# An attention unit's first items computed together, a written table of steps for the second unit, and router constants kept on chip

## The chip, the cores and the metric

The kernel runs on the 8 cores of one Trainium2 chip. Each core has five engines that run their own instruction streams and meet at semaphores: TensorE (PE in the profile) for matrix products, VectorE (DVE), ScalarE (ACT) and GpSimd (POOL) for element-wise work, and SyncE (SP), which here only issues DMA transfers. The cores don't talk to each other. The metric is the device time of the slowest core, in microseconds.

## The reference

A macaron block on x of shape 4 x 1024 x 128, in fp32. `ffn` is a mixture of 64 experts of width 64 with a shared expert; each token takes 8 experts, chosen in 4 of 8 groups. `attn` has 16 heads of width 64 with rotary positions.

```python
x = x + 0.5 * ffn(layernorm(x))
x = x + attn(layernorm(x))
x = x + 0.5 * ffn(layernorm(x))

# ffn: scores = sigmoid(x @ gate_w.T); choice by scores + gate_bias; weights from scores, scaled by 2.5
# y = sum_e cw[:, e] * ((silu(x @ Wg[e]) * (x @ Wu[e])) @ Wd[e]) + shared expert
# attn: q, k = rope(q), rope(k); softmax(q k^T / 8) v; @ out_w + out_b
```

## The kernel before

Two cores share one batch entry. Each runs the first expert stage on all 1024 tokens (it needs them for keys and values), then attention for its own 512 queries, then the second expert stage on its 512 tokens. Products are made in a reduced fp32 format with operands split in a high and a low half: ScalarE copies the high half, VectorE or GpSimd subtracts for the low half, and three products (high-high, low-high, high-low) stand for one exact product.

**Expert stage** (`ffn_stage`, L99). Experts go in 32 pairs. At the head: normalising on VectorE (L60 to L87, the eight operations of L82), transposes on TensorE, high and low halves of x (L330, L405), router products (L577 to L579), scores, choice of experts on VectorE (L444 to L491). SyncE's queue begins, in both expert stages, with the loads of the router weights `gate_w`, its bias, the shared expert's weights and a 64-wide table `twice` (L220 to L223), and only then the expert pairs (L230). GpSimd waits for the first three (`const_in` 48, L268), splits the router weights (L269, L271), then the shared expert's (L272, L274), then the first five pairs' low halves (L279, first stage only), and then waits for the routing weights. TensorE waits for the router split at L572. ScalarE splits five pairs' high halves (L323) and then copies the first hidden blocks (L367, L369).

**Attention stage** (`attention_stage`, L672). Eight units of two heads. A unit has three items (L623): its queries, and its keys in two halves. Of unit 0, an item is made in plain and in row-exchanged form by `first_project` (L1199), and VectorE does all of its rotary work from PSUM (`first_item`, L1122). For later units an item passes through `project` (TensorE), `raw_rows` (ScalarE), an exchange of rows by four DMA transfers (`swap`), `sin_term` (GpSimd), `cos_term` and `add_terms` (VectorE), `high_part` (ScalarE) and `low_part` (VectorE). The values are projected in 16 groups (`project_values`), copied by ScalarE (`values_out`). Eight products of scores (`max_scores`) and their reductions (`pair_max`, L1085) give the row maxima, `negate` (L1094) their negative, `turn_max` transposes these, `row` copies them, and each `scores` product adds them with a fourth product (L1290). Then come the exponentials (`exps`), the products with the values, sums and denominators.

The order on each engine is written out by hand as a loop over steps g from -9 on: step g works on key block g mod 8 of unit g div 8. Tables say which step does what. The items of unit U start at steps 8U - 16, 8U - 14 and 8U - 11 (`ITEM_AT`), so those of unit 1 at -8, -6 and -3, and later parts follow after 1, 3, 4 and 5 steps (L627). The eight maxima of unit U stand in steps 8U - 9 to 8U - 2. In unit 0 two of the three items are made ahead of the loop, the third in step -9, since its PSUM banks are those of the first two (L690, L691). `turn_max(0)` runs seven identity products first (L1260), each in two passes. `widen` (L982) spreads the value bias for a product with the output weights (`value_bias`, step 1).

```python
ITEM_AT = [-16, -14, -11]
V_AT = {-9: 1, -8: 1, -7: 2, -6: 1, -5: 2, -4: 2, -3: 2, -2: 1}
item_ps = [proj[:], turned[:], turned[:]]
exchanged_ps = [st[:, 0, :], st[:, 1, :], proj[:]]
```

## Time and profile before

| | us |
|---|---|
| times of three runs | 511.27, 524.87, 526.01 (median 524.87) |
| the profiled execution | 509.97 |
| its span on the slowest core (core 3) | 508.2 |
| spans of all cores | 501.6 to 508.2 |
| busy on core 3: TensorE, VectorE, ScalarE, GpSimd | 475.7, 364.7, 290.2, 263.3 |
| first expert stage, attention, second expert stage begin at about | 0, 173, 413 |

A row of a timeline names the start and length of an instruction (or of several alike, with their count), the engine, the line of the kernel, and the tiles written and read; square brackets hold the idle time of the engine ahead of it and what ended it. The expert stages' tiles are called `ffn_...`, those of attention `attn_...`, and `arena` is memory shared by the stages. The granted clock (PEclk) is the share of TensorE's full 2.4 GHz that it was given in a stretch: 0.50 is 1.2 GHz. Products run overlapped, so their durations are longer than the distance from one start to the next, which is what they cost.

### The profile page before, as it was taken

To read this page: it belongs to the slowest core of one execution; us is meant where nothing else is said; L and a number is where in the kernel's file an instruction comes from. 1 tells how busy PE (TensorE), PEld (TensorE's weight loads), DVE (VectorE), ACT (ScalarE), POOL (GpSimd) and SP (SyncE) were. 2 spreads that over 40 slices of the span, in tenths; PEclk is the share of its full clock that TensorE was granted. 3 is DMA by queue.
4 is the path that set the end of the run, shared out by engine and by line. 5 is a ranking of instruction groups with operands and counts; after the bars stand their busy time and mean duration, and the time that the engine had idled before them with its cause. 6 is when DMAs were issued, how large, how long until landed. Compare 5 with 4: busy or idle time off the path is not lost. (4 is left out here: it accounts for less than half of the span.)

```text
span 508.2 us, 7354 instructions; the slowest of 8 cores (501.6 to 508.2 us)
## 1 busy us (share of the span) xinstructions
PE 475.7 (94%) x2324; PEld 311.4 (61%) x2324; DVE 364.7 (72%) x611; ACT 290.2 (57%) x473; POOL 263.3 (52%) x191
## 2 busy tenths in 40 slices
PE   3998999999999789999999999999999978999995
PEld 3875788888888655644444444444345466768883
DVE  5578887777777687978787878887851276388663
ACT  2794566666665455646555555555443327877762
POOL 1439766666664422257665656657380301376663
PEclk9998999999999999999999999999999988999999
DMA  5208366667437101202121212111110017295510
GB/s 162 78 20 190 97 146 172 174 172 184 124 110 227 28 0 41 53 22 52 25 71 31 65 37 59 42 43 42 23 21 1 21 44 213 69 287 145 149 43 21
DMA packets 30646, 44.53 MB, mean 88 GB/s; under 512 B 9168, under 2 KB 20560, under 8 KB 30480
## 3 DMA queue, kind: packets, MB, share of 16 engines
q1 hardware_dynamic: 30608, 44.06, 33.7%
q8 instruction: 19, 0.31, 0.3%
q14 instruction: 19, 0.16, 0.1%
HBM read 37.83 MB, written 0.68 MB: 76 GB/s over the span
## 5 line engine op out<-in xcount | busy, mean ns | idle before, releaser
L292 POOL TENSOR_TENSOR ffn_h_lo<-ffn_h,ffn_h_hi 128x512 fp32r<-128x512 f32 x62 | 80.7, 1301 | 61.5 <-ACT ffn_h_hi L353 61.3
L962 ACT ACTIVATE arena<-attn_st 128x1024 f32<-128x1024 f32 x64 | 65.6, 1024 | 57.9 <-PE attn_st L1290 57.9
L1085 DVE TENSOR_REDUCE attn_mx<-attn_max 128x2 f32<-128x1024 f32 x60 | 73.1, 1219 | 31.9 <-PE attn_max L1253 31.8
L520 PE MATMUL ffn_bank<-ffn_x_hi,ffn_w_hi 128*128 128x512 f32 x192 | 77.2, 402 | 2.3 <-ACT arena L369 2.3
L521 PE MATMUL ffn_bank<-ffn_x_hi,w_lo 128*128 128x512 f32 x192 | 76.6, 399 | 0.0
L522 PE MATMUL ffn_bank<-ffn_x_lo,ffn_w_hi 128*128 128x512 f32 x192 | 75.5, 393 | 0.0
L437 DVE TENSOR_TENSOR ffn_sgc<-ffn_bank,ffn_cw_wide 128x512 f32<-128x512 f32 x72 | 49.7, 690 | 31.8 <-ACT ffn_bank L379 30.2
L379 ACT ACTIVATE ffn_bank<-ffn_bank 128x512 f32<-128x512 f32 x72 | 41.9, 582 | 49.6 <-PE ffn_bank L522 49.4
L353 ACT ACTIVATE ffn_h_hi<-ffn_h 128x512 fp32r<-128x512 f32 x96 | 60.2, 627 | 16.6 <-DVE ffn_h L440 11.3
L1300 PE MATMUL attn_o_ps<-arena,attn_vp 128*64 128x512 f32 x256 | 69.0, 618 | 0.1
L880 POOL TENSOR_TENSOR arena<-arena 128x1024 f32<-128x1024 f32 x22 | 58.4, 2652 | 9.2 <-ACT arena L962 8.7
L440 DVE TENSOR_TENSOR ffn_h<-ffn_sgc,ffn_bank 128x512 f32<-128x512 f32 x80 | 55.0, 687 | 2.7
L869 POOL TENSOR_TENSOR arena<-arena 128x512 f32<-128x512 f32 x21 | 33.2, 1583 | 23.0 <-DMA arena<-arena 22.9
L520 PE MATMUL ffn_bank<-ffn_h_hi,ffn_w_hi 128*128 128x512 f32 x96 | 39.4, 410 | 5.2 <-POOL ffn_h_lo L292 3.5
L520 PEld LDWEIGHTS ffn_bank<-ffn_x_hi,ffn_w_hi 128*128 128x128 f32 x192 | 36.6, 190 | 11.1 <-issue 2.7
L522 PEld LDWEIGHTS ffn_bank<-ffn_x_lo,ffn_w_hi 128*128 128x128 f32 x192 | 36.9, 192 | 8.8
L521 PEld LDWEIGHTS ffn_bank<-ffn_x_hi,w_lo 128*128 128x128 f32 x192 | 36.6, 191 | 8.0
L279 POOL TENSOR_TENSOR w_lo<-ffn_raw,ffn_w_hi 128x384 fp32r<-128x384 f32 x32 | 33.6, 1057 | 13.3 <-ACT ffn_w_hi L323 13.3
L877 POOL TENSOR_TENSOR arena<-arena 128x1024 f32<-128x1024 f32 x8 | 19.1, 2382 | 40.6 <-PE attn_misc L1312 36.2
L286 POOL TENSOR_TENSOR arena<-arena 128x512 f32<-128x512 f32 x19 | 26.2, 1396 | 24.5 <-DVE ffn_tmp L491 24.5
L521 PE MATMUL ffn_bank<-ffn_h_hi,w_lo 128*128 128x512 f32 x96 | 38.5, 401 | 0.0
L522 PE MATMUL ffn_bank<-ffn_h_lo,ffn_w_hi 128*128 128x512 f32 x96 | 38.0, 396 | 0.0
(231 smaller groups left out, 863.1 us busy)
## 6 DMA issues: line engine op xcount, KB each, us to landing
ffn_cw_wide<-routing SPq DMA_DIRECT2D x72, 256.0 KB, 4.3
ffn_raw<-in_w_pairs SPq DMA_DIRECT2D x64, 192.0 KB, 6.4
arena<-arena SPq DMA_DIRECT2D x84, 64.0 KB, 2.0
attn_rden<-softmax_sums SPq DMA_DIRECT2D x14, 128.0 KB, 3.1
arena<-in_rope SPq DMA_DIRECT2D x1, 1024.0 KB, 9.3
attn_w_raw<-in_w_kq SPq DMA_DIRECT2D x7, 128.0 KB, 2.9
x_sb<-in_x SPq DMA_DIRECT2D x2, 256.0 KB, 3.9
arena<-in_w_v SPq DMA_DIRECT2D x1, 512.0 KB, 9.1
```

Of the source, the lines that this page charges most:

```text
L292: nc.gpsimd.tensor_tensor(h_lo[:, i % H_RING, :], h[:, i % H_RING, :], h_hi[:, i % H_RING, :].bitcast(F32), ALU.subtract).then_inc(lo_done, 1)
L353: nc.scalar.activation(h_hi[:, i % H_RING, :], src, ACT.Copy).then_inc(hi_done, 1)
L379: nc.scalar.activation(dst, gate_ps[k % 2][:], ACT.Silu).then_inc(silu_done, 1)
L437: nc.vector.tensor_tensor(sgc[:, b, :], silu, factor, ALU.mult).then_inc(t_done, 1)
L440: nc.vector.tensor_tensor(h[:, i % H_RING, :], sgc[:, b, :], up_ps[b][:], ALU.mult).then_inc(h_done, 1)
L520: nc.tensor.matmul(out, hi, mov_hi, start=first, stop=False, **kw)
L521: nc.tensor.matmul(out, lo, mov_hi, start=False, stop=False, **kw)
L522: return nc.tensor.matmul(out, hi, mov_lo, start=False, stop=last, **kw)
L880: nc.gpsimd.tensor_tensor(acc_p[:], acc_p[:], slot(U, kb), ALU.add).then_inc(sum_pool, 1)
L962: nc.scalar.activation(p[:, g % RING, :, :], st[:], ACT.Exp, scale=HD ** -0.5).then_inc(exp_done, 1)
L1085: nc.vector.tensor_reduce(mx[:, qt, :, kh], max_out(U, n)[:], AX.X, ALU.max).then_inc(max_read, 1)
L1300: last = nc.tensor.matmul(o_ps[i * HD:(i + 1) * HD, :], vp[:, kb, at:at + HD], p[:, g % RING, i, :], start=(kb == 0), stop=(kb == KB - 1))
```

## The change

1. The split router weights, the router bias and the table `twice` are allocated once for the whole kernel. The second expert stage neither loads nor splits them.
2. GpSimd splits the shared expert's weights, in both expert stages, only after VectorE has written the low halves of x. The last of the five early low splits of pairs (first stage) moves behind the wait for the routing weights.
3. All three items of unit 0 are projected ahead of the value groups; the third uses the two banks of the maxima. Maxima of unit 0 alternate between the score banks and those, the other way round. Low halves come in the order 2, 0, 1, between the first maxima.
4. Unit 1's items get a table of their own (`SECOND`), a few steps later; unit 2's items start at 1, 3, 5 instead of 0, 2, 5. The maxima of unit 1 stand in steps 1 to 6 (two in 3 and in 5), those of unit 2 in steps 8 to 14 (two in 11).
5. The seven identity products ahead of unit 0's turn are gone. The first three score products of step 0 are issued ahead of the turn; only the fourth waits for the row.
6. `widen` moves from step 0 to -4, the bias product from step 1 to 0, and the value groups' table changes.

```diff
@@ ffn_stage
+            if first_stage:
                 sp.dma_start(gate_w[:], dram["gate_w"]).then_inc(const_in, 16)
                 sp.dma_start(gate_bias[:], dram["gate_bias"].partition_broadcast(P)).then_inc(const_in, 16)
-            sp.dma_start(sh_raw[:], dram["w_shared"]).then_inc(const_in, 16)
-            sp.dma_start(twice[:], dram["twice"]).then_inc(twice_in, 16)
+            sp.dma_start(sh_raw[:], dram["w_shared"]).then_inc(shared_in, 16)
+            if first_stage:
+                sp.dma_start(twice[:], dram["twice"]).then_inc(twice_in, 16)
...
-            pool.wait_ge(const_in, 48)
+            if first_stage:
+                pool.wait_ge(const_in, 32)
                 nc.gpsimd.tensor_copy(gw_hi[:], gate_w[:]).then_inc(gw_split, 1)
...
+            pool.wait_ge(shared_in, 16)
+            pool.wait_ge(xt_evac, subs)
             nc.gpsimd.tensor_copy(sh_hi[:], sh_raw[:]).then_inc(shared_split, 1)
...
-            for n in range(split_before):
+            for n in range(split_before - 1):
                 split_low(n)
             pool.wait_ge(cw_ready, subs)
+            split_low(split_before - 1)
...
-            pe.wait_ge(gw_split, 2)
+            if first_stage:
+                pe.wait_ge(gw_split, 2)
@@ attention
+EARLY_ITEMS = {2: [1, 3, 5]}
+EARLY_PAIRS = {1: {1: 1, 2: 1, 3: 2, 4: 1, 5: 2, 6: 1}, 2: {8: 1, 9: 1, 10: 1, 11: 2, 12: 1, 13: 1, 14: 1}}
+SECOND = {"project": [-6, -3, 0], "raw": [-5, -2, 1], "term": [-2, -1, 2], "cos": [-1, 0, 2], "add": [-1, 0, 3],
+          "high": [-1, 0, 3], "low": [0, 1, 4]}
+WIDEN_AT = -4
-V_AT = {-9: 1, -8: 1, -7: 2, -6: 1, -5: 2, -4: 2, -3: 2, -2: 1}
+V_AT = {-9: 2, -8: 2, -7: 2, -6: 1, -5: 2, -4: 1, -3: 1, -2: 1}
-BIAS_AT = 1
+BIAS_AT = 0
-        item_ps = [proj[:], turned[:], turned[:]]
-        exchanged_ps = [st[:, 0, :], st[:, 1, :], proj[:]]
+        item_ps = [proj[:], turned[:], max_ps[:, 0, :]]
+        exchanged_ps = [st[:, 0, :], st[:, 1, :], max_ps[:, 1, :]]
-            return st if U == 0 and n % 2 else max_ps
+            return st if U == 0 and n % 2 == 0 else max_ps
@@ ScalarE: high halves of unit 0
+            high_part(0, 0)
             for v in range(2):
                 values_out(v)
-            high_part(0, 0)
-            for v in range(2, 4):
+            high_part(0, 1)
+            for v in range(2, V_BEFORE):
                 values_out(v)
+            high_part(0, 2)
@@ VectorE
-            for j in range(2):
+            for j in range(ITEMS):
                 first_item(j)
...
+                for pair in pairs_at(g)[:-1]:
+                    pair_max(*pair)
...
+                for pair in pairs_at(g)[-1:]:
+                    pair_max(*pair)
+                if g == FIRST:
+                    low_part(0, 2)
+                    low_part(0, 0)
+                if g == FIRST + 2:
+                    low_part(0, 1)
@@ TensorE: waits of unit 0's maxima, and the turn
                 if at == 0:
-                    pe.wait_ge(xt_evac, KH)
+                    pe.wait_ge(first_sin, 2)
                 if at == 1:
-                    pe.wait_ge(first_sin, 2)
+                    pe.wait_ge(first_sin, ITEMS)
+                    pe.wait_ge(lo_done, 1)
...
-                if U == 0:
-                    pe.wait_ge(v_act, V_GROUPS - 1)
-                    keep_busy(nc, o_ps, ident, WARM_SCORES)
                 pe.wait_ge(neg_done, U + 1)
@@ TensorE: the loop
-            first_project(0)
-            first_project(1)
+            for j in range(ITEMS):
+                first_project(j)
             for v in range(V_BEFORE):
                 project_values(v)
             for g in range(FIRST, LAST):
+                if main_at(g) is not None and g > 0:
+                    scores_open(g)
                 if main_at(g) is not None:
-                    scores(g)
+                    scores_close(g)
+                if g == TURN_AT:
+                    scores_open(0)
                 if unit_at(g, TURN_AT) is not None:
                     turn_max(unit_at(g, TURN_AT))
...
+                for pair in pairs_at(g)[1:]:
+                    max_scores(*pair)
```

`scores_open(g)` is the old `scores(g)` up to its third pair of products, `scores_close(g)` the fourth with its wait for the row.

## Rows read from the trace of the kernel before

**Rows 1.** The cores: us from first to last instruction, mean granted TensorE clock

```profile
core 1: 505.7 us, clock 0.981
...
core 3: 508.2 us, clock 0.988
```

**Rows 2.** Timeline, PE, core 3, 182 to 233: start us, us, engine, line, operation [idle]

```profile
182.55 0.40 PE L1228 MATMUL attn_o_ps<-attn_k_hi,attn_x_hi 128*128 128x512 f32 x1
...
182.78 0.39 PE L1229 MATMUL attn_o_ps<-attn_k_hi,attn_x_lo 128*128 128x512 f32 x1
...
191.81 0.47 PE L1195 MATMUL attn_proj<-attn_x_hi,attn_w_hi 128*128 128x512 f32 x1 [1.28 <-DVE attn_turned L1055]
...
199.45 0.51 PE L1253 MATMUL attn_st<-attn_k_hi,attn_q_hi 64*128 64x512 f32 x2
...
201.48 0.50 PE L1253 MATMUL attn_max<-attn_k_hi,attn_q_hi 64*128 64x512 f32 x2
...
205.44 1.72 PE L96 MATMUL attn_o_ps<-ident 128*128 128x128 f32 x14
...
214.04 2.05 PE L1237 MATMUL attn_misc<-arena,attn_oc 128*128 128x128 f32 x16
...
221.65 0.50 PE L1282 MATMUL attn_st<-attn_q_hi,attn_k_hi 64*128 64x512 f32 x2
...
224.02 0.50 PE L1282 MATMUL attn_st<-attn_q_hi,attn_k_hi 64*128 64x512 f32 x2
...
227.28 0.50 PE L1282 MATMUL attn_st<-attn_q_hi,attn_k_hi 64*128 64x512 f32 x2
...
232.83 0.50 PE L1282 MATMUL attn_st<-attn_q_hi,attn_k_hi 64*128 64x512 f32 x2
```

**Rows 3.** The same timeline, DVE

```profile
181.37 0.75 DVE L1049 SCALAR_TENSOR_TENSOR arena<-attn_st,attn_qk_bias,arena 128x512 f32<-128x512 f32 x1
...
183.50 0.74 DVE L1049 SCALAR_TENSOR_TENSOR arena<-attn_st,attn_qk_bias,arena 128x512 f32<-128x512 f32 x1
...
207.32 0.17 DVE L1094 TENSOR_REDUCE attn_neg<-attn_mx 128x8 f32<-128x16 f32 x1
```

**Rows 4.** The costliest groups: busy us, mean ns of one | idle before, releaser

```profile
L1085 DVE TENSOR_REDUCE attn_mx<-attn_max 128x2 f32<-128x1024 f32 x60 | 73.1, 1219 | 31.9 <-PE attn_max L1253 31.8
```

**Rows 5.** The timeline of the first unit, ACT

```profile
194.45 0.69 ACT L949 ACTIVATE arena<-attn_proj,attn_qk_bias 128x512 f32<-128x512 f32 x1
...
208.24 0.60 ACT L968 ACTIVATE attn_neg_row<-attn_misc 128x512 fp32r<-128x512 f32 x1 [1.45 <-PE attn_misc L1266]
```

**Rows 6.** The same timeline, POOL

```profile
199.09 1.28 POOL L869 TENSOR_TENSOR arena<-arena 128x512 f32<-128x512 f32 x1 [1.85 <-DMA arena<-arena]
```

**Rows 7.** The chain that ended last, second expert stage: start us, us, what

```profile
416.35 0.43 SPq L230
```

**Rows 8.** Timeline, PE, core 3, second expert stage

```profile
427.87 0.76 PE L520 MATMUL ffn_bank<-ffn_x_hi,ffn_w_hi 128*128 128x512 f32 x1 [2.29 <-ACT arena L369]
...
443.36 0.50 PE L550 MATMUL ffn_bank<-ffn_cw,ffn_select 128*128 128x512 f32 x1 [0.26 <-DVE ffn_h L433]
```

**Rows 9.** The same timeline, core 1

```profile
426.85 0.47 PE L520 MATMUL ffn_bank<-ffn_x_hi,ffn_w_hi 128*128 128x512 f32 x1 [1.34 <-ACT arena L369]
...
440.85 0.50 PE L550 MATMUL ffn_bank<-ffn_cw,ffn_select 128*128 128x512 f32 x1 [0.26 <-DVE ffn_h L433]
```

**Rows 10.** Stretches, core 3: busy us (count) of each engine, PEclk, DMA share, GB/s

```profile
428.00:430.00 2.00, 2.00 (x5) 1.61 (x6) 1.88 (x14) 1.18 (x3) 0.00 (x0) 0.50 0.56 199
```

**Rows 11.** Timeline, DVE, normalising: first expert stage and attention

```profile
9.59 3.22 DVE L82 TENSOR_SCALAR arena<-x_sb,ffn_scores,ffn_stat 128x128 f32<-128x128 f32 x8
...
177.08 2.14 DVE L82 TENSOR_SCALAR attn_o_t<-x_sb,attn_o_t,attn_stat 128x128 f32<-128x128 f32 x8
```

**Rows 12.** Timeline, POOL, first expert stage, low splits of weights

```profile
15.84 5.29 POOL L279 TENSOR_TENSOR w_lo<-ffn_raw,ffn_w_hi 128x384 fp32r<-128x384 f32 x5 [3.36 <-ACT ffn_w_hi L323]
```

**Rows 13.** Granted TensorE clock in 40 equal slices of 12.7 us, tenths

```profile
PEclk9998999999999999999999999999999988999999
```

124 lines of the change are left out of this document (63 added, 61 removed).

## The prediction

> **What bounds the kernel now.** I read the cores first [rows 1]: the time is that of core 3, 508.2 us of span, and what lies around the span makes it 509.97 us (1.8 us more). Core 1 is 2.5 us shorter. Next the stretches of 20 us, for the places where TensorE isn't full: in both expert stages and in the steady attention units it is busy all the time, so only the heads of the three stages have something to give. The timeline of TensorE around the first unit shows the largest one [rows 2]. A step of the steady loop opens every 2.37 us, or 3.26 us with a projection in it (221.65, 224.02, 227.28). Ahead of step 0 the engine waits: 1.28 us at 191.81 for VectorE's third item, and 1.72 us of identity products at 205.44, which compute nothing and only fill a wait. VectorE's timeline gives the reason [rows 3]: the negated maxima stand at 207.32, and everything of step 0 follows them.
>
> **The attention head, new order.** Removed: 14 records of identity products. Moved: the third item of unit 0 is computed with the first two, ahead of the value products, in two banks of the maxima. Added: two waits of small reach (the first maximum in those banks waits for the third item's sine term and first low half). I walk the new queues with old durations.
>
> TensorE has done the first two items at 182.55 in either order. From there a product of 128x512 costs 0.23 us (182.55 to 182.78) [rows 2]. Between two maxima of this phase with six products lie 2.03 us (199.45 to 201.48), so a maximum costs 2.03 - 6 x 0.233 = 0.63 us. Up to the eighth maximum and the last value group the new order has 6 (third item) + 48 (16 value groups) + 6 (two projections of unit 1) = 60 products and 8 maxima: 14.0 + 5.0 = 19.0 us, so 201.6 if it never waits. I find one wait that counts. VectorE needs 2.13 us for a first item (181.37 to 183.50) [rows 3], so the third ends at 181.4 + 6.4 = 187.8; then a reduction (1.2 us [rows 4]) and the low half of the third item come before the second maximum may start, near 189.6. TensorE, done with six value groups by 188.8, waits 0.8 us. Later VectorE needs 1.2 us a maximum while TensorE needs 2.0, so it keeps up. The eighth maximum is at TensorE near 200.6, its reduction ends near 202.1, and the negation stands at 202.4 instead of 207.3.
>
> The three score products that need no maximum are issued before the turn, inside this wait. ScalarE's widening of the value bias, which stood just ahead of the first exponential, goes to step -4, where ScalarE waits for value products anyway. Turn (5.55 us from 227.28 to 232.83 for two steps, less 2 x 2.37: 0.8 us [rows 2]), copy of the row (0.60 us [rows 5]) and the closing product end at 204.2. The third projection of unit 1 (0.9 us) and the bias product (2.0 us, row 214.04 of [rows 2]), now in step 0, put step 1 at 207.0.
>
> Steps 1 to 7 hold 7 x 2.37 = 16.6 us with one maximum each, one more maximum (0.3), three projections at 0.89 (2.7) and the turn of unit 1 (0.7): 20.3 us. Step 8 would open at 227.3; it opened at 232.83 [rows 2] with one maximum of unit 2 already done, which makes 232.5. Without waits the gain is 5.2 us. But unit 1's eight maxima now fall in steps 1 to 6, on one pair of banks, so each waits for the reduction before. VectorE has in these steps eight reductions (9.1 to 9.8 us), seven cosine, sum or low-half operations (4.2), the two bias sums (1.4) and the first softmax sum (1.2): 16 to 16.7 us against TensorE's 17.5, in an order in which they often wait for each other. On SyncE's queue the exchanges of unit 1 move with their steps and only the loads of later units' weights stand behind them, needed from step 1 on. The exchange of rows from the raw copy to the sine term takes 4.0 us (195.14 to 199.09, [rows 5, 6]); the second one therefore gives its term at 207.1 and its high half at 208.4, where the first maximum of unit 1 would start at 208.0: 0.45 us lost. At the maxima of steps 3, 4 and 6 I find 0.6, 0.2 and 0.2, at the turn 0.1, and 0.3 where two maxima stand in one step: together 1.9. Attention gives 5.2 - 1.9 = 3.4 us. The bounds: 5.2 if VectorE hides everything, and about 0.3 if in each of the two doubled steps a whole reduction and maximum lie open (2 x 1.55 us more). From step 8 on the order is the old one, and TensorE is full, so nothing is absorbed.
>
> **Second expert stage.** Removed: three loads at the head of SyncE's queue, two small operations on GpSimd, and TensorE's wait for them. The chain that ended last runs through this queue, the router loads and behind them the pair loads from 416.35 [rows 7], then ScalarE's splits, which wait for them, and TensorE behind ScalarE. Only the shared load stays ahead (under 0.5 us), so the pair loads start some 2.3 us earlier. ScalarE's own work then sets the pace, as on core 1: TensorE's wait for the copy is 2.29 us on core 3 and 1.34 us on core 1 [rows 8, 9]. The gain is 0.95 us on core 3, none on core 1. The shared split, alone on GpSimd but now behind the low half of x, ends by my walk 0.2 us after its first product stood; that product lies ahead of TensorE's wait for ScalarE, which covers it. Without that cover it costs 0.2 us. On core 3 the wait is followed by a granted clock of 0.50, the 1.2 GHz level [rows 10]: from its end to the next wait pass 15.49 us against 14.00 on core 1 [rows 8, 9]. If the shorter wait keeps the 2.4 GHz level, 1.49 us more come back. I leave that out, since the level differs by core, and keep it as upper bound: 2.4 us. Then core 1 (505.7) would set the time, so no more than 2.5 us of it count.
>
> **First expert stage.** The shared split goes behind the low halves of x. On core 3 it lies now beside VectorE's normalising: eight such operations take 3.22 us, and in attention, with GpSimd idle, 2.14 [rows 11]. So 1.08 us at most. But the fifth low split of weights is moved behind the routing wait, ahead of GpSimd's products (a row of 1.06 us by 5.29 for five [rows 12]). I take 0.5 us; bounds 1.1 and, if that split lies open, -0.6.
>
> A rule bears on this: the Trainium skill (GPSIMD Engine Reference, section 1, Specifications) says that GpSimd shares its SBUF interfaces with VectorE and that they collide with VectorE instructions of two SBUF inputs. The normalising operation here has one tensor input and two per-partition scalars and is slower all the same, so by the rule alone this term would be near zero and the sum 0.5 us smaller.
>
> **Sum.** 3.4 + 0.95 + 0.5 = 4.9 us, so core 3 at 503.3 and the profiled execution at 505.1 instead of 509.97. The three times shown are 511.27, 524.87 and 526.01; the profiled execution belongs with the lowest, and the median lies 14.9 us above it. The heads that change are the same there, so the median becomes 524.87 - 5.0 = 519.9 us. A median that falls with the lower time would be 505 to 506.
>
> **Rivals.**
> VectorE becomes the bound of steps 1 to 7: for it, 16.7 us of its work against 17.5 and single banks; against it, much of that work can run while scores and values do. The gain in attention falls to 0.3, the total to 1.8: 523.1. Chance 0.17.
> Everything lies well: 5.2 + 2.4 + 1.1 = 8.7 us, 516.2, and a little more passes 2% (10.5 us). Chance 0.1, of which 0.05 is over 2%.
> The loads and splits outside attention change nothing, since another core sets the time: 3.4 us, 521.5. This is inside the forecast's range and its chance.
> The other side: TensorE's clock falls in the head. In the second expert stage a wait of 2.29 us after a stretch of thinner work was followed by clock 0.50 [rows 8, 10]. The new head has waits of 0.8 and 0.6 us and no identity products over the last one. At half clock a product costs 0.2 us more, so 25 products eat the whole gain, and all 60 with their maxima would cost some 14 us: 524.87 + 9 = 534. Against it: with a wait of 1.28 us in the same place [rows 2] the clock stayed at its upper level (tenths 9 in the slices of the head, against 8 near 420 [rows 13]). Chance of a time slower than before by over 2% 0.05, slower at all 0.1. The Trainium skill (TensorE: Matmul & The Clock Gate, section Why this matters for your kernels) advises against idle gaps between bursts of products, since the clock then drops; that speaks against taking the filler out, and this trace agrees only for the longer wait at 427.87.
>
> **Numbers.** Forecast (3 to 7 us less, 518 to 522 on the median) 0.63; VectorE bound 0.17; all well 0.1; clock 0.1. The range takes in the VectorE case and, at the lower end, a median that falls with the lower of the times shown: 503 to 523.5. About 2% is what a measurement of this kernel can tell from no change: faster 0.07, within 0.88, slower 0.05.
>
> **What would show it.** Right: the negation 5 us earlier against the first item's start, one wait of 0.8 us before the second maximum, step 8 some 3.4 us earlier, TensorE's wait for the copy near 1.3 us on core 3, VectorE's eight normalising operations near 2.2 us in the first stage. Wrong: waits of TensorE for the reduction of more than 0.6 us in steps 1 to 6, a granted clock of 0.5 between items and step 8, or the products of GpSimd over a microsecond later in the first stage. A time beside another group of runs than I take it with would make the prediction wrong without touching a step.

## The result and the profile after

The median is 508.07 us over 20 runs of the changed kernel, beside 510.08 over 20 of the one before. In some runs of either kernel the cores of one half of the chip are slower and the time is some per cent longer, and every ratio and every mean over runs below leaves these out. The ratio is 0.997, with a 95% interval of 0.9956 to 0.9983. So the change gives 0.3%, some 1.5 us (0.9 to 2.2), where the prediction had 4.9 to 5.0. It is a real gain, and under 2%.

The numbers of this section are of one profiled execution (508.67 us, slowest core 6); I say where a value is a mean over its eight cores. The cores after [rows 1]:

```profile
core 1: 505.5 us, clock 0.977
...
core 3: 505.5 us, clock 0.990
...
core 6: 506.8 us, clock 0.984
```

TensorE's timeline of the first unit, core 6, the counterpart of [rows 2] (L1278 is the maximum, L1303 opens the scores of a step, L1316 closes them with the maxima's row, L1288 turns the maxima):

```profile
180.42 0.47 PE L1237 MATMUL attn_proj<-attn_x_hi,attn_w_hi 128*128 128x512 f32 x1
...
190.43 0.50 PE L1278 MATMUL attn_max<-attn_k_hi,attn_q_hi 64*128 64x512 f32 x2 [0.45 <-DVE attn_k_lo L1102]
...
203.21 0.50 PE L1303 MATMUL attn_st<-attn_q_hi,attn_k_hi 64*128 64x512 f32 x2
...
204.10 0.66 PE L1288 MATMUL attn_misc<-ident,attn_neg 128*128 128x128 f32 x4
205.53 0.49 PE L1316 MATMUL attn_st<-attn_neg_row,attn_one_row 64*128 64x512 f32 x2 [0.78 <-ACT attn_neg_row L994]
...
208.63 0.50 PE L1303 MATMUL attn_st<-attn_q_hi,attn_k_hi 64*128 64x512 f32 x2
...
211.02 0.50 PE L1278 MATMUL attn_max<-attn_k_hi,attn_q_hi 64*128 64x512 f32 x2 [1.20 <-ACT attn_k_hi L966]
...
221.30 0.50 PE L1278 MATMUL attn_max<-attn_k_hi,attn_q_hi 64*128 64x512 f32 x2 [0.48 <-DVE attn_mx L1108]
...
227.92 0.50 PE L1278 MATMUL attn_max<-attn_k_hi,attn_q_hi 64*128 64x512 f32 x2 [0.39 <-DVE attn_mx L1108]
...
230.93 0.66 PE L1288 MATMUL attn_misc<-ident,attn_neg 128*128 128x128 f32 x4 [0.36 <-DVE attn_neg L1117]
...
247.34 0.50 PE L1278 MATMUL attn_max<-attn_k_hi,attn_q_hi 64*128 64x512 f32 x2 [0.39 <-DVE attn_mx L1108]
```

VectorE on the same core, for [rows 3]:

```profile
182.10 0.75 DVE L1072 SCALAR_TENSOR_TENSOR arena<-attn_st,attn_qk_bias,arena 128x512 f32<-128x512 f32 x1
...
184.23 0.74 DVE L1072 SCALAR_TENSOR_TENSOR arena<-attn_st,attn_qk_bias,arena 128x512 f32<-128x512 f32 x1
...
186.35 0.74 DVE L1072 SCALAR_TENSOR_TENSOR arena<-attn_max,attn_qk_bias,arena 128x512 f32<-128x512 f32 x1
...
203.68 0.17 DVE L1117 TENSOR_REDUCE attn_neg<-attn_mx 128x8 f32<-128x16 f32 x1
```

I count from the first product of the stage, 180.42. The negation starts 23.3 us behind it, against 27.6 in [rows 3] (207.32 - 179.69): 4.4 us earlier. Step 1 opens 28.2 us behind it. And then the gain melts: TensorE waits 1.20, 0.48, 0.39 and 0.36 us in steps 1 to 7, and 0.39 us once more in step 12 (the row at 247.34). The first of these waits goes back over ScalarE's high half, VectorE's sum and GpSimd's sine term to the exchange of rows. The second exchange of unit 1, read from the timelines of ScalarE, SyncE's queue and GpSimd, for [rows 5, 6]:

```profile
202.48 0.68 ACT L975 ACTIVATE arena<-attn_proj,attn_qk_bias 128x512 f32<-128x512 f32 x1
```

```profile
203.19 0.51 SPq L849 DMA_DIRECT2D arena<-arena  x1
203.74 0.59 SPq L850 DMA_DIRECT2D arena<-arena  x1
204.37 0.59 SPq L849 DMA_DIRECT2D arena<-arena  x1
205.01 1.78 SPq L850 DMA_DIRECT2D arena<-arena  x1
```

```profile
208.26 1.28 POOL L895 TENSOR_TENSOR arena<-arena 128x512 f32<-128x512 f32 x1 [5.22 <-DMA arena<-arena]
```

From the end of the raw copy (203.16) to the sine term pass 5.1 us, where [rows 5, 6] had 4.0; the fourth issue takes 1.78 us, where the second and third take 0.59.

The second expert stage on core 3, for [rows 8, 10]: its wait for ScalarE's copy, the next wait, and the clock behind the first.

```profile
426.37 0.48 PE L529 MATMUL ffn_bank<-ffn_x_hi,ffn_w_hi 128*128 128x512 f32 x1 [1.06 <-ACT arena L377]
440.38 0.50 PE L559 MATMUL ffn_bank<-ffn_cw,ffn_select 128*128 128x512 f32 x1 [0.27 <-DVE ffn_h L442]
```

```profile
428.00:430.00 2.00, 2.00 (x11) 1.00 0.00 0
```

The wait is 1.06 us instead of 2.29, the clock is at its 2.4 GHz level, and from one wait to the next pass 14.01 us instead of 15.49. This stage, from its first product to the end of the span, takes 92.7 us on core 3, against 94.6 before: the first wait ends 0.7 us earlier, 1.5 us come back with the clock, and 0.3 us are lost again behind that.

The first expert stage holds what I had not looked for. TensorE's timeline and stretches on core 6, where the third route product waits for VectorE:

```profile
41.30 0.50 PE L559 MATMUL ffn_bank<-ffn_cw,ffn_select 128*128 128x512 f32 x1 [1.38 <-DVE ffn_h L442]
43.34 0.77 PE L529 MATMUL ffn_bank<-ffn_h_hi,ffn_w_hi 128*128 128x512 f32 x1 [0.61 <-DVE ffn_h_lo L425]
45.71 0.77 PE L529 MATMUL ffn_bank<-ffn_h_hi,ffn_w_hi 128*128 128x512 f32 x1 [0.32 <-DVE ffn_h_lo L425]
```

```profile
42.00:44.00 2.00, 1.39 (x6) 0.78 0.96 264
44.00:46.00 2.00, 1.68 (x5) 0.50 1.00 229
46.00:48.00 2.00, 2.00 (x6) 0.50 1.07 227
48.00:50.00 2.00, 2.00 (x6) 0.52 0.97 224
```

(Columns as in [rows 10], TensorE alone: busy us and count, clock, DMA share, GB/s.) Behind the wait of 1.38 us the granted clock is 0.50, the 1.2 GHz level, until 50 us. Cores 0, 1, 2 and 4 fall too, 3, 5 and 7 don't, though all eight wait 1.29 to 1.39 us there. In the kernel before, four cores waited 1.38 to 1.40 us and four 0.94; the clock fell on cores 1 and 5 of the first four and on core 3 of the second. Core 6 was one of those that waited 0.94 us, and it stayed at 1.00:

```profile
38.92 0.50 PE L550 MATMUL ffn_bank<-ffn_cw,ffn_select 128*128 128x512 f32 x1 [0.94 <-DVE ffn_h L433]
```

### The profile page after: what moved, and what is told of

Read it like the earlier page. It is cut to its first block and busy times, and to the rows that moved or that the text cites. A ratio compares the mean times of both kernels' runs of the same rounds, so it can differ in the third digit from the quotient of the medians.

```text
span 506.8 us, 7330 instructions; the slowest of 8 cores (501.0 to 506.8 us)
## 1 busy us (share of the span) xinstructions
PE 476.4 (94%) x2310; PEld 310.7 (61%) x2310; DVE 362.6 (72%) x611; ACT 290.2 (57%) x473; POOL 260.9 (51%) x189
## 5 line engine op out<-in xcount | busy, mean ns | idle before, releaser
L895 POOL TENSOR_TENSOR arena<-arena 128x512 f32<-128x512 f32 x21 | 32.2, 1531 | 29.5 <-DMA arena<-arena 29.4
L1303 PEld LDWEIGHTS attn_st<-attn_q_hi,attn_k_hi 64*128 64x128 f32 x128 | 11.9, 183 | 41.4 <-issue 20.8
```

## The experiments

One table first. "Ratio" is to the kernel before on the same chip, with its interval. "Mean core" is the mean span over the eight cores and all these runs. The other columns are means over the eight cores of the profiled execution, in us: step 8 and the end of attention counted from its first product; the first expert stage from VectorE's first normalising operation to that product; the second from its first product to the end (slowest core in brackets).

| kernel | ratio | mean core | step 8 | end | first stage | second stage |
|---|---|---|---|---|---|---|
| before | 1 | 505.3 | 53.0 | 233.9 | 168.5 | 93.1 (94.6) |
| changed | 0.997 (0.9956 to 0.9983) | 503.9 | 52.0 | 233.4 | 169.2 | 92.8 (93.5) |
| attn_only | 0.9985 (0.9967 to 1.0004) | 504.3 | 51.6 | 232.9 | 168.8 | 93.4 (96.5) |
| ffn_only | 0.9967 (0.9951 to 0.9982) | 504.8 | 53.0 | 233.9 | 169.2 | 92.7 (93.5) |
| early_exchange | 0.9958 (0.994 to 0.9977) | 503.3 | 51.4 | 232.7 | 169.0 | 92.5 (93.2) |
| two_issues | 0.9954 (0.9935 to 0.9973) | 503.6 | 51.1 | 232.4 | 169.6 | 92.8 (94.1) |
| half_reduce | 0.9926 (0.9903 to 0.995) | 501.9 | 50.5 | 231.2 | 168.6 | 92.6 (93.6) |
| both | 0.9908 (0.9882 to 0.9935) | 501.5 | 50.2 | 231.0 | 168.8 | 92.9 (93.6) |
| spread_dve | 0.9996 (0.9977 to 1.0015) | 505.5 | 52.1 | 234.9 | 168.9 | 92.5 (93.4) |
| best | 0.9975 (0.9957 to 0.9993) | 505.1 | 51.7 | 234.6 | 169.5 | 92.6 (93.9) |
| no_filler | 1.0049 (1.0026 to 1.0071) | 506.8 | 54.6 | 235.0 | 168.2 | 92.9 (94.6) |
| fifth_early | 0.9962 (0.9943 to 0.9981) | 503.7 | 51.8 | 233.1 | 168.8 | 92.6 (93.3) |
| shared_early | 0.9972 (0.9952 to 0.9992) | 504.3 | 51.5 | 232.9 | 170.0 | 92.8 (93.6) |
| early_fifth | 0.9943 (0.9924 to 0.9963) | 503.0 | 51.3 | 232.5 | 168.7 | 92.7 (93.5) |
| pool_order_before | 0.9945 (0.9928 to 0.9963) | 503.9 | 51.6 | 232.8 | 168.4 | 92.7 (93.5) |
| hold_clock | 0.9935 (0.9914 to 0.9956) | 503.3 | 51.3 | 232.6 | 168.9 | 93.2 (93.6) |
| hold_early | 0.9925 (0.9898 to 0.9951) | 502.6 | 50.5 | 231.7 | 168.9 | 92.8 (94.0) |
| hold_early_fifth | 0.9916 (0.9893 to 0.9938) | 502.4 | 50.6 | 231.9 | 168.8 | 92.8 (93.7) |

The runs were made in five groups, and the kernel before isn't equally fast in all of them: its mean time is 509.2 us beside the changed kernel, 509.7 beside the four runs from early_exchange to both, 509.9 beside attn_only, ffn_only, spread_dve and best, 509.6 beside no_filler, fifth_early, shared_early and early_fifth, and 510.4 beside pool_order_before and the three with hold in their name. If that is the chips', the ratios take it out; if it is scatter, it is in them. So two ratios from different groups are told apart only where more than 0.2% lies between them.

The same attention stage stands in six of these kernels (changed, attn_only, fifth_early, shared_early, pool_order_before, hold_clock); its end lies between 232.6 and 233.4 and is 232.95 on the mean. So the attention edit gives 0.9 us against 233.9. Most of the scatter goes with one thing in the traces: on 27 of these 48 cores the second exchange of unit 1 takes 3.9 to 4.1 us, and the stage ends at 232.5; on the other 21 it takes 4.5 to 5.2 us, and the stage ends at 233.5.

### The halves of the change

attn_only is the kernel before with the new attention stage, ffn_only the changed kernel with the old one (the functions are exchanged whole).

> The kernel before with the attention stage of the changed kernel; both expert stages as before. Theory A+B (the attention head gives 4.2 us at the turn and step 1, of which the late exchange and the reductions on one pair of banks take all but 0.5 back; the expert stages give nothing to the slowest core): the attention stage ends 0.5 us earlier after its first product, as in the changed kernel, and the time is 0.5 to 1.5 us under that of before, the same as with the whole change. Rival (the expert stages give most of the measured 1.5 us): no difference to before, under 0.5 us.

> The changed kernel with the attention stage of before (identity products and old order). My prediction had 1.4 us for the two expert stages. The trace of the changed kernel says 0 for the first one (VectorE's normalising faster by up to 1.1 us, but the attention stage starts no earlier) and 0.3 us on the mean core, 1.9 us on core 3, for the second. Theory (another core sets the time): 0 to 0.7 us under before. Rival (the prediction's terms hold and are hidden in the whole change by something else): 1.4 us or more under before.

Attention alone lowers the mean core by 1.0 us, and the slowest core of a run, on the mean over runs, by as much (508.1 to 507.2). The expert stages alone lower the mean core by 0.5 us, but the slowest by 1.7 (508.1 to 506.4): with the loads 4 of 24 cores take 94.6 to 96.5 us for the second stage (before, attn_only, no_filler), and without them none of 120 takes over 94.1. The time is that of the slowest core, so this half gives as much as the other or more; the whole change isn't faster by its ratio than this half alone (0.997 beside 0.9967), though in another group. "0 to 0.7" was too low, and the rival, "1.4 or more", was right in size but not in mechanism, as the runs on the first stage show.

### The late exchange: early_exchange and two_issues

```diff
-SECOND = {"project": [-6, -3, 0], "raw": [-5, -2, 1],
+SECOND = {"project": [-6, -4, 0], "raw": [-5, -3, 1],
```

> Base: the changed kernel. The second item of unit 1 is projected at step -4 instead of -3 and its raw copy and exchange are at step -3 instead of -2; all else stays. Theory A (the late exchange: its sine term comes 5.1 us after the raw copy, and the first maximum of unit 1 waits for it): TensorE's wait of 1.2 us before that maximum vanishes on every core, step 2 opens near 31.7 us after the first product of the attention stage instead of 32.0 to 33.0, and the whole second of it is kept at step 8, so the kernel is about 1 us shorter. Theory B (VectorE's queue with its reductions on one pair of banks sets the pace of steps 1 to 7): step 2 opens earlier by the same, but the waits for the reductions in steps 3 to 7 grow by as much, step 8 moves by less than 0.3 us and the time by nothing.

```diff
                 for first in range(0, P, 2 * PAIR_ROWS):
                     ...
+                    if (U, j) == (1, 1) and first:
+                        continue
...
-                pool.wait_ge(swapped[b], 16 * 4 * (n // 2 + 1))
+                pool.wait_ge(swapped[b], 16 * 4 * (n // 2 + 1) - (32 if b else 0))
```

> Base: the changed kernel. The exchange of the second item of unit 1 has two of its four transfers left out (half of the rows are not exchanged; the sine term waits for two only). If SyncE's issues are what makes this exchange long (four issues take 3.6 us, the last alone 1.4 to 1.8 on cores 1, 3, 4 and 6), the sine term starts 1.2 us or more earlier, TensorE's wait before the first maximum of unit 1 falls under 0.2 us and step 2 opens near 31.9 us on every core. If the transfers themselves or their completion take the time, the sine term moves by less than 0.3 us and the wait stays at 0.8 to 1.2.

With the earlier exchange, core 4 (its PE timeline):

```profile
207.47 0.49 PE L1278 MATMUL attn_max<-attn_k_hi,attn_q_hi 64*128 64x512 f32 x2 [0.20 <-ACT attn_k_hi L966]
...
217.77 0.50 PE L1278 MATMUL attn_max<-attn_k_hi,attn_q_hi 64*128 64x512 f32 x2 [0.48 <-DVE attn_mx L1108]
...
224.38 0.50 PE L1278 MATMUL attn_max<-attn_k_hi,attn_q_hi 64*128 64x512 f32 x2 [0.39 <-DVE attn_mx L1108]
...
227.75 0.66 PE L1288 MATMUL attn_misc<-ident,attn_neg 128*128 128x128 f32 x4 [0.73 <-DVE attn_neg L1117]
```

The wait of 1.20 is 0.20, and the three behind it are the same or longer. Step 2 opens at 32.0 on the mean (32.6 in the changed kernel), step 8 and the end are 0.6 and 0.7 us earlier. The four kernels that have this edit and the maxima in their old places, with the reduction whole (early_exchange, early_fifth, hold_early, hold_early_fifth), end at 232.2 on the mean, 0.8 us before the six without; the mean core is 0.7 us shorter in each of the three pairs that differ by this edit alone. Compared at an equal length of the exchange the gain is 0.9 us on the cores where it takes 3.9 to 4.1 us (231.6 against 232.5) and 0.8 on the others (232.6 against 233.5). So theory A's loss is real and near its 1 us, but the wait ahead of the first maximum isn't all of it: in hold_clock that wait is 0.20 us on every core, and hold_early still ends 0.9 us before it.

With two issues fewer, step 2 opens at 31.7, but the mean core gains only 0.3 us; the sine term comes 2.7 us after the raw copy on six cores and 3.9 and 4.3 us on the other two. SyncE's four issues are on this path. In the changed kernel's second exchange the fourth is long (1.42 to 1.84 us) on six cores and 0.57 to 0.59 on cores 0 and 5, the two where the first maximum of unit 1 waits 0.20 us and no more; in hold_clock no core has a long one. In early_exchange the second issue is long on two cores (1.52 and 1.54), and on five others the exchange takes 5.3 to 5.9 us though all its issues are short. Why an issue or a transfer is long stays open.

### The reductions: half_reduce and both

```diff
-nc.vector.tensor_reduce(mx[:, qt, :, kh], max_out(U, n)[:], AX.X, ALU.max)
+nc.vector.tensor_reduce(mx[:, qt, :, kh], max_out(U, n)[:, :, 0:BANK // 2] if U in (1, 2) else max_out(U, n)[:], AX.X, ALU.max)
```

> Base: the changed kernel. In units 1 and 2 the reduction takes the maximum over 256 of 512 columns, so half of the scores are left out of the running maximum. The reduction falls from 1.2 us to about 0.65. Theory A: the exchange is as late as before, step 2 opens at 32.0 to 33.0 us, step 8 is at most 0.3 us earlier. Theory B: the waits for the reduction (0.3 at step 3, 0.48 at step 4, 0.39 at step 6, 0.36 at the turn of unit 1, 0.39 at step 12) shrink to under 0.1 each, step 8 opens about 1.5 us earlier and step 16 about 2 us; the kernel is 1.5 to 2 us shorter.

> Base: the changed kernel with both edits, the earlier exchange and the reduction over half the columns in units 1 and 2. If the two losses are separate they add: steps 1 to 8 take 20.3 to 20.8 us, the work alone, instead of 22.9 to 24.4, step 8 opens near 49 us after the first product, and the kernel is about 3 us shorter than the changed one. If A and B are one loss seen twice (the engine meets the same queue at the next place), the result equals the better of the two alone.

In half_reduce the reduction of units 1 and 2 takes 0.69 us, and of TensorE's four waits on core 6 two are left, of which the one at the turn grew from 0.36 to 0.87 us:

```profile
208.50 0.49 PE L1278 MATMUL attn_max<-attn_k_hi,attn_q_hi 64*128 64x512 f32 x2 [0.20 <-ACT attn_k_hi L966]
227.49 0.66 PE L1288 MATMUL attn_misc<-ident,attn_neg 128*128 128x128 f32 x4 [0.87 <-DVE attn_neg L1117]
```

Step 8 opens 1.5 us and the stage ends 2.2 us earlier than in the changed kernel's profiled execution, as theory B had it; against the mean of the six (51.6 and 232.95) it is 1.1 and 1.8, and the mean core is 2.0 us shorter. Theory B's "under 0.1 each" holds for the maxima on this core and not for the turn. Between steps 12 and 16, where unit 2's maxima stand doubled, 11.7 us pass instead of 12.2. Both edits together give 1.5 us at step 8 and 2.0 at the end against the mean of the six, 2.5 on the mean core, where 3 were expected: they add only in part. Steps 1 to 8 then take 21.9 us, not 20.3 to 20.8. What is left, 1.6 us over the work, is chiefly the turn of unit 1, which waits 0.6 to 1.2 us on the eight cores: it stands behind the negation, and this behind VectorE's last reduction, a low half and a cosine product that takes 1.83 us on core 2 of both, with GpSimd's softmax sums beside it (DVE and POOL):

```profile
223.91 1.83 DVE L1087 TENSOR_TENSOR attn_turned<-arena 128x512 f32<-128x512 f32 x1
```

```profile
222.80 5.15 POOL L906 TENSOR_TENSOR arena<-arena 128x1024 f32<-128x1024 f32 x2
```

### Other places for the maxima: spread_dve and best

```diff
-EARLY_PAIRS = {1: {1: 1, 2: 1, 3: 2, 4: 1, 5: 2, 6: 1}, 2: {8: 1, 9: 1, 10: 1, 11: 2, 12: 1, 13: 1, 14: 1}}
+EARLY_PAIRS = {1: [(1, 0), (1, 2), (2, 1), (3, 1), (4, 0), (5, 0), (5, 2), (6, 0)],
+               2: [(8, 0), (8, 2), (9, 1), (10, 1), (11, 0), (12, 0), (13, 0), (14, 0)]}
...
+                if g in (6, 14):
+                    pair_max(*pairs_at(g)[-1])
+                    negate(g // KB + 1)
```

(A pair is step and slot: 0 behind the scores, 1 behind the values, 2 behind a projection.)

> The changed kernel with the maxima of units 1 and 2 placed so that at least two other pieces of a step (scores, values, a projection: each about 1 us) lie between one maximum and the next, but for one pair, and with VectorE's reduction ahead of the cosine product and the sums in those steps. Nothing is left out. Theory B (maxima too close on one pair of banks, each waiting 1.2 us of reduction): the waits 0.48, 0.39, 0.36 and 0.39 shrink to one of about 0.4, step 8 opens 0.8 us earlier and the end of the stage comes 1.3 us earlier than in the changed kernel. Rival (VectorE's sum of work is too much whatever the places): no gain, step 8 within 0.3 us of the changed kernel.

> The kernel of the run before this one, with the earlier exchange of unit 1's second item too. If the two losses are separate, the attention stage ends 2 us earlier than in the changed kernel (0.7 from the exchange as measured alone, 1.3 from the places), and the kernel is 3 us or more faster than before, near 506 us. If they are one loss, it equals the better one alone (1.3 us).

A miss. Step 8 opens where it did (52.1), and steps 16 to 24 take 25.4 us instead of 24.2. On core 3 the largest wait is new:

```profile
260.69 0.50 PE L1284 MATMUL attn_max<-attn_k_hi,attn_q_hi 64*128 64x512 f32 x2 [1.01 <-DVE attn_mx L1107]
```

```profile
256.63 2.88 DVE L1086 TENSOR_TENSOR attn_turned<-arena 128x512 f32<-128x512 f32 x1
```

The cosine product ahead of this maximum's reduction lies beside GpSimd's sum (255.54 to 258.95) on this core and took 2.88 us, where one that runs alone takes 0.7. At step 8 the result is the rival's, no gain. But the edit changes two things at once, the places of the maxima and the order of VectorE's queue, so it doesn't show that VectorE's sum of work is what counts, nor what the places alone are worth; and that the order costs the 1.2 us of steps 16 to 24 is read from this one core. The exchange on top of it (best) gives 0.3 to 0.4 us.

### The identity products: no_filler

```diff
 # the kernel before
                     pe.wait_ge(v_act, V_GROUPS - 1)
-                    keep_busy(nc, o_ps, ident, WARM_SCORES)
```

> The kernel before without the identity products ahead of the turn of the first unit, and nothing else. Theory (they fill a wait for the negated maxima and cost nothing): steps 0, 1, 8 and the end of attention come within 0.1 us of before (28.8, 31.6, 53.0 and 233.9 after the first product) and the clock stays at its upper level. Rival (they hold the clock): a granted clock under 1.0 between step 0 and step 8, and steps later by 0.2 us for each product in it.

The theory fell; this is the one result that I'd have bet against. The kernel is 0.5% slower, 1.5 us on the mean core and 2.5 on the slowest. TensorE on core 1, and two stretches:

```profile
207.69 1.09 PE L1265 MATMUL attn_misc<-ident,attn_neg 128*128 128x128 f32 x4 [2.88 <-DVE attn_neg L1094]
...
209.30 0.63 PE L1281 MATMUL attn_st<-attn_q_hi,attn_k_hi 64*128 64x512 f32 x2
```

```profile
206.00:210.00 4.00, 2.31 (x10) 0.55 0.39 90
210.00:214.00 4.00, 4.00 (x19) 0.60 0.00 0
```

Behind 2.88 us of idle TensorE the clock is at the 1.2 GHz level on this core till 213 us. The other seven wait 2.0 us for the negated maxima; cores 0, 3 and 6 fall too, for 3.4 us each, cores 2, 4, 5 and 7 don't. In the kernel before, with the products in their place, none of the eight falls in the head. The attention stage ends at 237.1 on core 1 and at 235.3 to 235.4 on the other three that fell, at 234.2 to 234.3 on the four that didn't. So the products before the turn held the clock. The changed kernel has none and stays at 1.00 on all eight cores; its wait there is 0.78 us, and three score products fill the rest. That this is the reason is likely and wasn't tested.

### The first expert stage

```diff
 # fifth_early: the fifth split in its old place
-            for n in range(split_before - 1):
+            for n in range(split_before):
                 split_low(n)
             pool.wait_ge(cw_ready, subs)
-            split_low(split_before - 1)
 # shared_early: the shared split at the head of the queue
-            pool.wait_ge(xt_evac, subs)
```

pool_order_before has both, early_fifth the first and the earlier exchange. hold_clock adds to the changed kernel:

```diff
+                    if first_stage and i == subs + LOOSE_FIRST:
+                        keep_busy(nc, y_ps[1], ident, 5)
                     if k in choice_of and i >= subs + LOOSE_FIRST:
                         route(k)
```

> The changed kernel with the fifth low split of the first expert stage back in its old place, ahead of the wait for the routing weights on GpSimd. Theory C (in the changed kernel this split, 1.01 us, and GpSimd's products behind it make TensorE's wait at the third route product 1.38 us on every core, where before it was 0.94 on four of eight, and on cores 0, 1, 2, 4 and 6 the granted clock falls behind that wait; so what VectorE wins is given back): the wait is 0.94 on some cores again, and from the first route product to the first product of attention pass 141.3 us on the mean core instead of 142.2, the kernel 0.5 to 1 us faster than the changed one. Rival (the wait has another cause and the fall of the clock comes and goes by core): wait and stretch as in the changed kernel, within 0.5 us of its time.

> The changed kernel with the split of the shared weights no longer behind the low halves of x, in both expert stages. My prediction gave this move 0.5 us of the first stage (VectorE's eight normalising operations beside it: 3.22 us instead of 2.14). If it is right, those operations take 3.1 to 3.3 us again on most cores, and the logits start about 0.7 us later after the first of them (4.3 instead of 3.65 on the mean core). Whether the stage is longer by as much is the question: by my prediction 0.5 us; by the rival, that the head's start and the clock level of each core hide it, nothing.

> The changed kernel with both moves on GpSimd taken back (the split of the shared weights at the head of its queue, the fifth low split ahead of the routing wait); residency and the attention stage stay. If the moves on GpSimd are what made the first expert stage 0.6 us longer on the mean core (169.1 us from VectorE's first normalising operation to the first product of attention, against 168.5 in the three kernels with the old order), it is 168.5 again, and the kernel as fast as or faster than the changed one. By my prediction (the moves gain 0.5) it is 0.5 us slower.

> The changed kernel with five identity products (into a bank of the down products that nothing holds there) ahead of the third route product of the first expert stage, where TensorE waits 1.38 us. Theory D (the wait is fixed by VectorE, and the granted clock that falls behind it on some cores is what costs: from the first route product to the first product of attention 143 us and more on three cores of the changed kernel, 141.1 to 141.7 on the others): the clock between 38 and 54 us stays at 1.00 on every core, that stretch is 141.3 us or less on all cores, and the slowest core, and so the kernel, is 1 to 2 us faster than the changed one (ratio to before 0.994 or less). Rival (the fall has another cause than the idle engine): the fall stays on as many cores and the time at 0.997.

First the old order against the new, over all profiled executions. From the first route product to the first product of attention a core takes 139.5 to 142.5 us in the four kernels with the old order on GpSimd (before, attn_only, no_filler, pool_order_before), and 142 or more on 2 of their 32 cores. In the eight with the whole new order it is 142 or more on 24 of 64, up to 143.8; with the fifth split alone put back on 3 of 24 (fifth_early, early_fifth, hold_early_fifth). These are the cores on which the clock is low late: over all 18 kernels it is at the 1.2 GHz level somewhere between 46.5 and 50 us on 39 of the 40 cores that take 142 us or more, and on 5 of the 104 others. A fall that is over by 46 us costs little: cores 0 and 4 of the changed kernel fell and took 141.4. shared_early has six of the slow cores among its eight. pool_order_before has none, its first stage is 168.4 us, and its ratio is 0.9945 (the changed kernel's is 0.997; in mean time it is 507.4 us against 507.8).

The four kernels with the old order have 168.5 us on the mean, the eight with the new one 169.1. So the moves on GpSimd cost about 0.6 us of the first stage on the mean core instead of giving 0.5, and the slow cores account for it: 0.31 more of them per core, at about 2 us each, is 0.6 (an estimate). With the fifth split back the stage is 168.8. shared_early, with the fifth split late and the shared one early, has the longest stage (170.0), though VectorE's normalising was slowed on three of its cores only (3.15 to 3.36 us; 2.14 to 2.46 on the others); in pool_order_before it was slowed on two (3.08 and 3.17).

What makes the clock fall is not settled. TensorE on core 0 of pool_order_before waits as long as in the changed kernel, and its clock stays at 1.00:

```profile
40.71 0.50 PE L557 MATMUL ffn_bank<-ffn_cw,ffn_select 128*128 128x512 f32 x1 [1.39 <-DVE ffn_h L440]
...
42.47 0.48 PE L527 MATMUL ffn_bank<-ffn_h_hi,ffn_w_hi 128*128 128x512 f32 x1 [0.34 <-DVE ffn_h_lo L423]
```

The wait behind it is 0.34 us here and 0.61 on core 6 of the changed kernel, but core 6 of the kernel before had 0.59 and didn't fall either.

hold_clock fills the wait: 0.26 us are left of 1.38. TensorE on core 1, and its stretches:

```profile
37.78 1.28 PE L96 MATMUL ffn_bank<-ident 128*128 128x128 f32 x10
39.32 0.53 PE L559 MATMUL ffn_bank<-ffn_cw,ffn_select 128*128 128x512 f32 x1 [0.26 <-DVE ffn_h L442]
```

```profile
42.00:44.00 2.00, 1.05 (x4) 1.00 1.02 238
44.00:46.00 2.00, 2.00 (x6) 0.51 1.07 237
```

The clock still falls to the 1.2 GHz level on cores 1 and 2 (there the stretch is 143.3 us), on two cores instead of five, where in the changed kernel three took over 143. On core 1 two more waits of 0.58 and 0.66 us stand between products behind the filled one, and the fall now comes at 44 instead of 42 us. On cores 4 and 5 the granted clock is 0.81 from before 30 to about 43 us, so "1.00 on every core" fails there ahead of the products. hold_early, with the same products, has three slow cores (142.8 to 143.3), so over the two it is 5 of 16, against 24 of 64 without the products: too few cores to call it a gain.

The kernel is faster than the changed one by its ratio (0.9935 against 0.997, 1.8 us) and by 0.6 us on the mean core and in mean time. The mean core is 0.6 us shorter, too, from early_exchange to hold_early and from early_fifth to hold_early_fifth. Each of these pairs is across two groups. But theory D isn't shown as its cause. The first stage is 0.3 us shorter than in the changed kernel's profile and 0.2 shorter than the mean of the eight, and the attention stage, whose code is the same, ends 0.8 us earlier, since none of its cores has a long exchange where the changed kernel has six. Whether the products have to do with that, the chip, or chance, no run here tells.

### A kernel faster than both: early_fifth, hold_early, hold_early_fifth

> The changed kernel with the earlier exchange of unit 1's second item and the fifth low split back in its place. If theory C holds beside A: the attention stage ends 0.7 us earlier as with the exchange alone, the first expert stage is 0.5 to 1 us shorter, and the kernel is about 3 us faster than before (ratio 0.993 to 0.994). If C falls: the ratio of the earlier exchange alone, 0.996.

> The changed kernel with the five identity products and the earlier exchange of unit 1's second item. If D and A hold and are separate: 1 to 2 us from the clock and 0.7 us from the exchange, ratio to before 0.992 to 0.994. If D falls: that of the exchange alone, 0.996.

> The kernel of the run before this one with the fifth low split back in its old place too. Without this hold it ran at 0.9943. If D holds, what the fifth split's place still gives is its 0.3 us of the first stage and no more: ratio 0.992. If the hold and the place of the split are two ways to the same 1 us, it equals the run before within 0.3 us.

All three came out as the sum of their parts, within their intervals. The best kernel has the change, the exchange one step earlier, the fifth split in its old place and the five identity products: 505.96 us beside 510.59 before on the same chip, ratio 0.9916 (0.9893 to 0.9938), 4.3 us where the change as it stands gives 1.5. The step from hold_early to it (0.9925 to 0.9916) is within the intervals, so whether the products and the split's place are two gains or one isn't decided. What the exchange gives is shown; of what the products give only the size is measured.

## Why the prediction was wrong

The step that failed is the largest term, the gain of the attention head: 3.4 us predicted, 0.9 measured. Its waits in steps 1 to 7, put at 1.9 us, took 3.1, and step 1 opened 0.9 us later than walked. With the first expert stage's term, whose sign was wrong (+0.5 predicted, -0.6 measured), it makes up the difference.

**The third item, the wait, the negation.** Right in mechanism. An item takes 2.13 us (182.10, 184.23, 186.35), the one wait is 0.45 us instead of 0.8, and the negation comes 4.4 us earlier instead of 4.9. It stands 23.3 us behind the first product where I had 22.7. Step 1 opens at 28.2 instead of 27.3: 0.6 us from the negation, 0.3 from the turn and the row copy, whose hand-overs between engines I had costed at nothing.

**Steps 1 to 7, "20.3 + 1.9".** Wrong in size. They took 23.4 us on the mean of the six kernels with this stage (51.64 - 28.2), 3.1 us over the work. I had the right places (the second exchange, the maxima of steps 4 and 6, the turn) and too little for them together. The exchange had 0.45 us: standing one step too late it takes 0.8 to 0.9 us of the end, as the kernels with the earlier exchange show, and where it is long, on 21 of 48 cores, 0.9 more. The reductions had 1.4 us: half_reduce, which only halves them, got back 1.1 us at step 8. Both edits together got back 1.5 of the 3.1 us; of the 1.6 left, the wait at the turn is 0.6 to 1.2 us, and the rest stays open. The 4.0 us of the exchange were read from one exchange of one core; of the eight second exchanges after, two took 3.9 us and six 4.8 to 5.2 us, with the longer issue.

**"From step 8 on the order is the old one."** This missed unit 2. Its maxima, too, stand in fewer steps, one of them doubled, with a wait of TensorE of 0.39 us at step 12, and half_reduce gets 0.7 us more behind step 8. Steps 8 to 15 take 25.5 us in the six kernels, 24.7 before, of which 0.3 is the maximum that stood in step 7. The rival "VectorE becomes the bound of steps 1 to 7" (0.3 us left of the gain) was nearer than the forecast in attention: 0.9 came, and the time it gave for the whole, 1.8 us less, is inside the measured interval, by luck, since it counts 1.4 us for the two expert stages. I gave it 0.17, because VectorE's 16.7 us of work fitted into 17.5; but TensorE waited for single reductions and for the negation all the same, so a sum that fits doesn't show that the queue keeps up. Whether the distance between a reduction and the next maximum is what counts isn't shown: spread_dve widened it, with another order of VectorE's queue, and gained nothing.

**Second expert stage.** Right in direction on core 3, too low in size: 1.9 us instead of 0.95. The wait ended only 0.7 us earlier, and the clock's 1.49 us, which I had kept as an upper bound, came back whole (15.49 to 14.01), less 0.3 us behind it. That no more than 2.5 us could count, as core 1 would set the time, holds for one execution; over many it is another core each time, and what the edit does is to take away the slow end of the spread (4 of 24 cores over 94.5 us, then none of 120).

**First expert stage.** VectorE's eight operations are faster as predicted (3.08 to 3.30 on five cores before, 2.14 to 2.36 on all after), and the stage is longer by 0.6 us on the mean of all executions. My lower bound, -0.6, was for the fifth split lying open, and the size matches it by luck: what the traces show is a clock that is low late on more cores. Putting the fifth split back brings the stage from 169.1 to 168.8 and these cores from 24 of 64 to 3 of 24, so the split's place and the clock are not two separate pieces. The rule that I cited (the Trainium skill, GPSIMD Engine Reference, section 1, Specifications) also names VectorE instructions in a mode that uses both ports, which I left out. No run here shows in which mode the normalising operation runs, so the page leaves room for the slower operation (3.22 us beside GpSimd, 2.14 alone), and I had no ground to set the term near zero by that rule.

**The clock in the new head.** The rival with a chance of 0.1 did not come in: 1.00 throughout the head. But such falls are real in two other places, the kernel before without its filler, where the removed products are shown to have held the clock, and the first expert stage, where what brings the fall stays open. There a fall costs up to 3 us a core, not the 9 that I wrote. The advice against idle gaps between bursts (the Trainium skill, TensorE: Matmul & The Clock Gate, section Why this matters for your kernels) is borne out by no_filler on four of its eight cores.

**The time.** I took the median of three, 524.87, as base; of 20 runs it is 510.08, where the profiled execution lay. The range reached down for that case. It doesn't touch a step.

## What to carry to other kernels

When a wait is removed by bringing work forward, the next unit's chain comes forward too: walk its longest hand-over (here raw copy, four issues, sine term, sum, high half) with the worst row of all cores, not with one row, and count for each bank pair the distance between a reduction and the next use. Before taking out filler products, or adding a microsecond to a wait in a stretch where TensorE is not full, look at the granted clock of every core behind it, and price the fall. Read several executions before you name a cause for half a microsecond: here an exchange that is long on some cores and not on others moves the end of a stage by 0.9 us with the same code. And where the slowest of eight cores is the time, compare spans over many runs: an edit that does little on the mean core can be worth more than one that does twice as much.

## What the runs showed of the hardware

- Identity products over a wait for the negated maxima kept TensorE at 2.4 GHz on all eight cores. Without them the wait is 2.0 us on seven cores and 2.88 on one; behind it TensorE ran at 1.2 GHz for 3.4 us on three cores, for 6.8 us on the one with 2.88, and not at all on four, in the same program and the same execution.
- In the first expert stage a wait of 1.38 us was followed by a fall on five cores of eight in the changed kernel and on none of the three cores of pool_order_before that waited 1.39 us. Cores on which it lasted beyond 46.5 us took about 2 us more up to the attention stage than the others (143.0 us on the mean of 40 against 141.0 of 104).
- A cosine product of two SBUF tensors on VectorE took 0.69 to 0.70 us alone; beside GpSimd's sums of 128x1024 it took 0.68 to 2.92 us, 0.80 at the median, and over 1 us in 47 of 288 cases (changed, both, spread_dve, all cores). The reduction out of PSUM took 1.21 to 1.23 us in either case.
- An issue on SyncE's queue took 0.59 us or, with the same shape and place, 1.42 to 1.84 us, by core. No run here tells why.
